# Splitting the issue of the first head half's K block loads between SyncE and ScalarE, and two buffers each for x1's rows and their normalised form

**Profiler page.** One profiled execution on the slowest core, in us unless ns is written; L12 is line 12 of the kernel. 1 busy time (PEld: TensorE's weight loads), 2 busy tenths in 40 slices (PEclk: granted clock), 3 DMA queues, 4 the chain that ended last, 5 costly groups with the idle time before them and its releaser, 6 DMA issues. The chain is left out here.

```text
span 1901.1 us, 58602 instructions
## 1 busy us (share of the span) xinstructions
PE 1552.0 (82%) x22400; PEld 1149.7 (60%) x22400; DVE 1267.1 (67%) x3941; ACT 800.1 (42%) x1727; POOL 1024.4 (54%) x1401
## 2 busy tenths in 40 slices
PE   3677888888978888888888888871399999999997
PEld 2466666666766666666666667661264665566465
DVE  3465866857768668577586686665676777677641
ACT  1444545545555455455554554441123322322331
POOL 8345746648467475575574755452214633643564
PEclk9788988889989889898888898785599999999999
DMA  1223223333333333333323333223103312311320
GB/s 39 79 80 83 84 78 105 101 84 86 100 94 86 83 96 105 80 89 95 105 85 86 97 106 81 87 83 131 45 11 102 98 39 86 111 53 65 104 67 22
DMA packets 124490, 157.39 MB, mean 83 GB/s; under 512 B 32816, under 2 KB 99392, under 8 KB 122048
## 3 DMA queue, kind: packets, MB, share of 16 engines
q1 hardware_dynamic: 116032, 128.65, 23.6%
q0 software_dynamic: 8192, 25.17, 4.4%
HBM read 86.36 MB, written 50.59 MB: 72 GB/s over the span
## 5 line engine op out<-in xcount | busy, mean ns | idle before, releaser
L1104 POOL TENSOR_TENSOR FS<-S,frow 32x512 f32<-32x512 f32 x256 | 301.5, 1178 | 208.4 <-DVE S L1299 171.1
L1763 PE MATMUL e_hp<-e_ht,e_w_sb 128*128 128x512 f32 x512 | 245.8, 623 | 14.5 <-ACT e_ht L1806 10.1
L1299 DVE TENSOR_TENSOR S<-s,FS 32x512 f32<-32x512 f32 x256 | 175.7, 686 | 117.3 <-PE s L630 112.5
L1111 POOL TENSOR_TENSOR rs<-ve,mhalf 128x1 f32<-128x1 f32 x192 | 104.9, 547 | 238.3 <-DVE ve L1319 227.1
L1776 PE MATMUL e_op<-e_w_sb,e_h 128*128 128x256 f32 x1024 | 232.7, 384 | 0.0
L1776 PEld LDWEIGHTS e_op<-e_w_sb,e_h 128*128 128x128 f32 x1024 | 189.8, 190 | 26.7 <-issue 0.5
L1075 POOL TENSOR_TENSOR rn<-ssq,mhalf 128x32 f32<-128x32 f32 x32 | 180.5, 5640 | 23.2 <-DVE ssq L1175 23.1
L1763 PEld LDWEIGHTS e_hp<-e_ht,e_w_sb 128*128 128x128 f32 x512 | 90.9, 194 | 101.4 <-issue 98.9
L1815 ACT ACTIVATE e_h<-e_hp,e_b_sb 128x512 f32<-128x512 f32 x128 | 87.8, 687 | 144.5 <-PE e_hp L1763 144.2
L1828 ACT ACTIVATE e_fin<-e_yb,e_shift,e_rs 128x256 f32<-128x256 f32 x64 | 38.3, 599 | 230.1 <-POOL e_shift L1667 230.1
L491 PE MATMUL ring<-w_kv,xr 128*128 128x512 f32 x256 | 119.2, 610 | 19.2 <-DVE w_o L1164 18.3
(11 more groups left out here) (212 smaller groups left out, 3425.7 us busy)
## 6 DMA issues: line engine op xcount, KB each, us to landing
p_d<-stage SPq DMA_DIRECT2D x16, 1024.0 KB, 5.2
PB<-p_d SPq DMA_DIRECT2D x256, 64.0 KB
e_w_sb<-in_L_ffn_w SPq DMA_DIRECT2D x16, 1024.0 KB, 7.4
xr<-in_xt SPq DMA_DIRECT2D x32, 256.0 KB, 3.4
bd<-kc SPq DMA_DIRECT2D x256, 32.0 KB, 2.0
LL<-kq SPq DMA_DIRECT2D x256, 32.0 KB, 2.0
xg<-in_xt SPq DMA_DIRECT2D x32, 256.0 KB, 4.0
inverse_d<-stage SPq DMA_DIRECT2D x32, 256.0 KB, 3.2
```

The costliest lines, as they stand in the source:

```text
L1104: g_.tensor_tensor(FS[own, :, :], st, frow[own, m % 2, :, c].unsqueeze(2).to_broadcast([32, 32, 16]), ALU.mult).then_inc(s_fs, 1)
L1111: g_.tensor_tensor(rs[:, i:i + 1], ve[:, i:i + 1], mhalf[:, 0:1], ALU.pow).then_inc(s_rs[i], 1)
L1299: last = TT_(st, gn, fs, ALU.add)
L1763: last = nc.tensor.matmul(hp[n % 2][:, :], w1_sb[:, par, k, f * P:(f + 1) * P], ht[:, k, th * 512:(th + 1) * 512], start=(k == 0), stop=(k ...
```

**Timings so far.**

| what | value |
|---|---|
| median of 3 executions | 1910.15 us (1903.79 to 1921.28) |
| the profiled execution | 1902.87 us, its span 1901.1 us |
| granted clock of TensorE, mean | 0.887 of full speed |
| TensorE matmul busy | 1552.0 us (82%) |
| VectorE busy | 1267.1 us (67%) |
| GpSimd busy | 1024.4 us (54%) |
| ScalarE busy | 800.1 us (42%) |
| loads of K blocks, 256 of 32 KB | 589 ns median to issue one, 2.0 us median from issue to landing |
| TensorE idle before `gram`, whole span | 55.4 us, put down to the loads of K blocks |
| attention stage | until about 1180 us; the experts' stage fills the rest |

**Task.**

```python
def step(S, inp):                       # per token, per sequence and head
    qt, kt, vt, at, gkt = inp
    Sp = S * jnp.exp(gkt)[..., None]
    u = jnp.einsum('bhk,bhkv->bhv', at, Sp) + vt
    S = Sp + jnp.einsum('bhk,bhv->bhkv', kt, u)
    o = jnp.einsum('bhk,bhkv->bhv', qt, S)
    return (S, o)
...
q = silu(x @ Wq); k = l2norm(silu(x @ Wk)); v = silu(x @ Wv)
log_f = log_sigmoid(x @ Wf); gamma = -sigmoid(x @ Wgamma); a = k * gamma * exp(log_f)
out = dplr_delta_rule(q, k, v, a, log_f) * sigmoid(x @ Wg1 @ Wg2)
attn = (layernorm(out) * norm_w) @ Wo
x1 = layernorm(x + attn)                # stored as "x1r"
xh = layernorm(x1)                      # "xh"; scores = (xh*g + b) @ centroids.T choose the expert
y = layernorm(x1 + experts(x1))         # the second stage, which the change leaves alone
```

**Patch.** Of the eight loads of K blocks of head half 0, SyncE issues the first four and ScalarE the other four. ScalarE does so in gap 6, behind the sigmoids of the decays and ahead of its copies of the first two solved tiles; it waits there for the same solves that SyncE waits for. The tiles x1r and xh become pairs used in turn, with a semaphore of their own for each buffer's store, and ScalarE's waits before it writes them go back two rows of tiles and not one. The loads of half 1 are as before.

```diff
--- before.py
+++ after.py
@@ -213,8 +213,8 @@
         og = sb("og", [P, 4, D])
         ognt = sb("ognt", [P, KH, P])
         y = sb("y", [P, 2, D])
-        x1r = sb("x1r", [P, D])
-        xh = sb("xh", [P, D])
+        x1r = sb("x1r", [P, 2, D])
+        xh = sb("xh", [P, 2, D])
         nt = sb("nt", [P, KH, P])
         sc_sb = sb("sc_sb", [P, 4, 8])
         stats = sb("stats", [P, 3, 6])
@@ -301,8 +301,8 @@
         s_ntc = sem("norm_affine")
         s_scr = sem("scores_summed")
         s_scc = sem("scores_copied")
-        s_x1st = sem("x1_stored")
-        s_xhst = sem("xh_stored")
+        s_x1st = [sem(f"x1_stored{i}") for i in range(2)]
+        s_xhst = [sem(f"xh_stored{i}") for i in range(2)]
         s_scst = [sem(f"scores_stored{i}") for i in range(4)]
 
         copied = dict(kv=s_kvs, q=s_qs, fg=s_sig, kt=s_kd, gram=s_ge, coef=s_cc, fw=s_n, bt=s_tt, bp=s_pt, ts=s_ll,
@@ -369,7 +369,7 @@
                     sp.wait_ge(s_ts, 4 * m - 2 + 2 * hg)
                 elif not hg:
                     sp.wait_ge(s_zero, 5)
-                for h in range(8):
+                for h in range(8 if hg else 4):
                     sp.dma_start(bd[16 * h:16 * h + 16, hg, h, :], kc[16 * h:16 * h + 16, hg, :]).then_inc(s_kb[hg], 16)
 
             def load_q_rows(m):
@@ -444,11 +444,11 @@
                 i = tile(gap, 10)
                 if i is not None:
                     sp.wait_ge(s_x1, i + 1)
-                    sp.dma_start(rows(x1_rows, i), x1r[:, :]).then_inc(s_x1st, 16)
+                    sp.dma_start(rows(x1_rows, i), x1r[:, i % 2, :]).then_inc(s_x1st[i % 2], 16)
                 i = tile(gap, 12)
                 if i is not None:
                     sp.wait_ge(s_xh, i + 1)
-                    sp.dma_start(rows(xh_rows, i), xh[:, :]).then_inc(s_xhst, 16)
+                    sp.dma_start(rows(xh_rows, i), xh[:, i % 2, :]).then_inc(s_xhst[i % 2], 16)
                 i = tile(gap, 15)
                 if i is not None:
                     sp.wait_ge(s_scc, i + 1)
@@ -468,8 +468,9 @@
                 m = on(gap, 12)
                 if m is not None:
                     store_inverse(m)
-            sp.wait_ge(s_x1st, 16 * NU)
-            sp.wait_ge(s_xhst, 16 * NU)
+            for i in range(2):
+                sp.wait_ge(s_x1st[i], 8 * NU)
+                sp.wait_ge(s_xhst[i], 8 * NU)
             for i in range(4):
                 sp.wait_ge(s_scst[i], 16 * NB)
@@ -690,7 +691,7 @@
                 pe.wait_ge(s_xh, w + 1)
                 bank_free("nt", w)
                 for k in range(KH):
-                    last = nc.tensor.transpose(bank("nt", w)[:, k * P:(k + 1) * P], xh[:, k * P:(k + 1) * P], ident[:, :])
+                    last = nc.tensor.transpose(bank("nt", w)[:, k * P:(k + 1) * P], xh[:, w % 2, k * P:(k + 1) * P], ident[:, :])
                 last.then_inc(s_nt, 1)
 
             def score(w):
@@ -837,6 +838,16 @@
                              src[:, ul].rearrange("p g (q e t) -> p g e t q", q=4, e=2), ACT.Copy)
                 last.then_inc(s_kd, 1)
 
+            def load_some_k_blocks(m):
+
+                act.wait_ge(s_kd, 2 * m + 2)
+                if m:
+                    act.wait_ge(s_ts, 4 * m - 2)
+                else:
+                    act.wait_ge(s_zero, 5)
+                for h in range(4, 8):
+                    nc.scalar.dma_start(bd[16 * h:16 * h + 16, 0, h, :], kc[16 * h:16 * h + 16, 0, :]).then_inc(s_kb[0], 16)
+
             def copy_gram(m, hg, uh):
                 i = 4 * m + 2 * hg + uh
                 act.wait_ge(s_gram, i + 1)
@@ -921,14 +932,16 @@
                 A(ognt[:, :, :], bank("tr", w)[:, 0:D].rearrange("p (k n) -> p k n", k=KH), ACT.Copy).then_inc(s_ogc, 1)
 
             def normalise_x1(w):
-                act.wait_ge(s_x1st, 16 * w)
-                act.wait_ge(s_xh, w)
-                normalise(w, 1, x1r[:, :], y[:, w % 2, :]).then_inc(s_x1, 1)
+                if w >= 2:
+                    act.wait_ge(s_x1st[w % 2], 16 * (w // 2))
+                    act.wait_ge(s_xh, w - 1)
+                normalise(w, 1, x1r[:, w % 2, :], y[:, w % 2, :]).then_inc(s_x1, 1)
 
             def normalise_xh(w):
-                act.wait_ge(s_nt, w)
-                act.wait_ge(s_xhst, 16 * w)
-                normalise(w, 2, xh[:, :], x1r[:, :]).then_inc(s_xh, 1)
+                if w >= 2:
+                    act.wait_ge(s_nt, w - 1)
+                    act.wait_ge(s_xhst[w % 2], 16 * (w // 2))
+                normalise(w, 2, xh[:, w % 2, :], x1r[:, w % 2, :]).then_inc(s_xh, 1)
 
             def copy_scores(w):
                 act.wait_ge(s_scr, w + 1)
@@ -999,6 +1012,7 @@
                 m = on(gap, 6)
                 if m is not None:
                     sigmoids(m)
+                    load_some_k_blocks(m)
                 m = on(gap, 14)
                 if m is not None:
                     copy_solved(4 * m)
@@ -1365,7 +1379,7 @@
                     moments(i, 1, y[:, i % 2, :], s_y)
                 i = tile(gap, 10)
                 if i is not None:
-                    moments(i, 2, x1r[:, :], s_x1)
+                    moments(i, 2, x1r[:, i % 2, :], s_x1)
                 for g, uh in ((2, 0), (4, 1)):
                     m = on(gap, g)
                     if m is not None:
```

**Effect.** Run time went down by 2.8%.

The changed kernel takes 1851.89 us (median of 4, 1849.84 to 1856.01) against 1908.05 us for the kernel before beside it (1903.79 to 1921.28). The ratio is 0.9721, with a 95% interval from 0.9686 to 0.9756: 53 us, or 2.8%, faster.

The account below looks back on a forecast made before the run. The prediction took TensorE's wait for half 0's K blocks, about 3.1 us per block, as the bound. Saving about 2.5 to 3 us in 16 blocks, 40 to 48 us less some loss, gave 1870 us, range 1845 to 1906 us.

Parts of the forecast that it names:

- The wait that goes: Attention stage, before half 0's grams: with four issues off SyncE, nearly the whole 3.1 us wait per block goes.
- The clock: Half 0's grams after the wait: 3.65 us against 1.99 later; up to 1.7 us more may come back.
- The limit: SyncE's loads of half 1 move forward by only 2.8 us; a shift much over 3 us meets a new wait.
- ScalarE's price: Four issues, about 2.4 to 2.8 us, before ScalarE's copies: out projection slips under 1 us, at no cost.
- The second buffers: Second buffers of x1r and xh: take away waits the trace doesn't show; counted as nothing.
- The sum: Attention stage: about 2.5 to 3 us in 16 blocks, 40 to 48 us, less some loss: 1870 us.
- some loss: Deduction from the 40 to 48 us gain for waits that take the old one's place; no size given.
- The forecast's rival: ScalarE's issues over 1 us each or slowing SyncE's inverse-block loads: gain gone, about 1930 us; slower by over 1%: 0.08.

**Why the prediction was right, and where its sum fell short.**

**The main cause.** TensorE works in a fixed order. Before the grams of the first head half (the products of keys and queries within a chunk) it stood still in each block until SyncE's eight loads of K blocks had been issued one after the other and had landed. Putting four of the issues on ScalarE took the wait for K blocks from 41.3 to 11.4 us between 200 and 1200 us, and the grams behind it from 3.65 to about 2 us, since the clock was no longer at half there. The split alone, with x1's rows and xh left in single buffers, took 1860.9 us against 1907.6 us (ratio 0.9746, 48 us), most of the 53 us of the whole change.

The split needs both of its effects. In one run SyncE was relieved of four other loads per block (p blocks, the scan's operands for the outputs), which ScalarE issued, so that K's blocks landed no earlier. The wait for K blocks stayed at 37.4 us, and with a ratio of 0.9899 (0.9857 to 0.9940) the time was not measurably below that of the kernel with the second buffers alone (0.9929, 0.9900 to 0.9958); the two ran on different chips, each with the kernel before beside it. In another K's blocks came early but SyncE was given four useless stores in their place. The kernel took 1885.5 us (ratio 0.9897), so that 34 of the 53 us were lost. Between 200 and 1200 us TensorE then waited 18.0 us at the matmuls that read p blocks and 14.9 us for x pairs (the rows of x for the next projections), which stand behind in SyncE's queue and cost 3.9 and 3.0 us in the changed kernel.

**The wait that goes: right.** The forecast said that nearly the whole 3.1 us per block would go, since the last load would land about when the solves end. It went from 3.05 to 0.43 us per block in ten blocks in the middle, for the first head half. "DMA: Bandwidth & Descriptors" of the Trainium skill says under "Issuing engines are not separate DMA queues" that starting transfers on several engines saves only the starting time of the sequencer, which it calls usually small beside the transfer. The traces agree that this time is what was saved, but here it is not small: eight issues took 5.66 us, and a load lands 2.0 us after its issue (median).

**The clock: seen, but not put into the sum.** The forecast noticed that the grams behind the wait took 3.65 us against 1.99 us for the same matmuls elsewhere, said that up to 1.7 us per block might come back, and left it out of its total of 2.5 to 3 us per block. It did come back: the grams took 3.3 to 3.7 us in ten blocks before and about 2 us after. In the block that the forecast was read from, the granted clock behind the wait was 0.50 (1.2 GHz), and it was 1.00 (2.4 GHz) at the grams after the change. "TensorE: Matmul & The Clock Gate" of the Trainium skill describes in "Part 1: The HAM clock gate" these two levels, set by how busy TensorE has been. The rows agree: the clock fell while TensorE stood still for 3.09 us, and rose again at 633.4 us, when it had worked without a pause since 625.28 us. The lower level reached further than the grams: of the 30 us stretch around the wait it took 6.6 us before and 1.0 us after, as a mean of ten blocks, and TensorE's busy time in the stretch fell by 1.79 us. A block in the middle became 4.1 us shorter (76.6 to 72.5) and not 2.5 to 3.

**The limit: right in kind, mostly wrong in place.** The forecast held that SyncE's later loads move forward by only 2.8 us and would be the next wait if TensorE's work moved by much over 3 us, and named the loads of the second head half. That SyncE's freed time is needed is shown by the 34 us that the useless stores cost. The loads that TensorE waited for with these stores were the p blocks and the x pairs, which come earlier in SyncE's order. In the changed kernel itself the new waits are small: that for the K blocks of the second half rose from 0.17 to 0.32 us per block, and those for p blocks and x pairs came to some 0.6 us.

**ScalarE's price: nearly right.** The forecast had the out projection slip by under 1 us, in front of a place where TensorE idles for x rows anyway, at no cost. The projection waited 1.08 us per block, and in three of ten blocks it also ran at the lower clock (1.7 to 2.05 us and not 1.1), while the wait for x rows fell from 1.44 to 0.10 us: one wait stands in for the other. With the four issues moved behind ScalarE's copies the old wait came back (17.1 us from 200 to 1200 us, where it was 17.3 before the change and 3.6 with it) and the new one went, and the time was 1848.7 us, 3 us below the changed kernel's median and with an interval of the ratio that overlaps its own.

**The second buffers: wrong.** The forecast counted nothing for them, because it saw no wait for the stores of x1r and xh. It rested on waits up to 1200 us and on a stage that ends at about 1180 us, while the stage's last matmul ends at 1296.3 us. From 1200 to 1300 us ScalarE waited 16.1 us for the stores of xh, and TensorE 10.0 us for ScalarE. The second buffers alone took 1893.9 us against 1907.6 us, 14 us less (ratio 0.9929, interval 0.9900 to 0.9958). Some 6 us of it, by the two traces, are these waits at the end of the stage. The other 8 lie in the middle; they go with less time at the lower clock (a mean granted clock of 0.890 to 0.894 in every execution, 0.883 to 0.889 before), and what brings that about is open. On top of the split the buffers are worth about 9 us by the medians and 5 us by the ratios (0.9721 against 0.9746), with intervals that overlap, so the times do not show whether they add to the split. The traces do in part: with the split alone ScalarE still waited 17.4 us for the stores of xh behind 1150 us, and in the changed kernel it does not.

**The sum.** Some 40 us were forecast (1870 us) and 53 us measured, inside the range that was given. That range, 1845 to 1906 us, is wide enough to hold the result with two terms at nothing that were not: the clock's share, about 1.8 us of TensorE's busy time in a block of the middle, and that of the buffers. The wait for K blocks, the forecast's only term, gave 2.5 us per block there, at the lower edge of its 2.5 to 3. Against the two stand the new waits for p blocks and x pairs, for which the sum took off only "some loss".

The forecast's rival, that ScalarE's issues take over 1 us each or slow SyncE's sixteen loads of inverse blocks, did not come about: in one block of the changed kernel the four issues took 2.60 us, and the sixteen took 12.04 us against 12.16 us before.

**What to carry to other kernels.**

Where one engine issues many small transfers in a row and the consumer needs the last of them, the issues are the latency: count them, and move some to an engine that has idle time at that moment, even if it must wait a little. Then look at what stands behind them in the same queue, because the gain lasts only as far as the next transfer comes forward too. A pause of TensorE costs more than its length when matmuls behind it run at half the clock, so put the difference between slow and fast rows of the same matmuls into the sum. And read the waits to the end of the stage: a wait for a store that is absent in the steady part can fill its tail.

**What the runs showed of the hardware.**

Two queues issuing at once hardly disturbed each other: ScalarE's four K block issues took 0.65 us each (2.60 / 4) while SyncE was issuing its sixteen loads of inverse blocks at 0.75 us each (12.04 / 16), against 0.76 us each (12.16 / 16) before. SyncE's four remaining K block issues took 0.76 us each (3.02 / 4), about the 0.71 us of before (5.66 / 8). This is one block of each kernel, and ScalarE's issues overlap with only the last 2.25 us of the sixteen (588.07 to 590.32 us).

A pause of the same length does not always cost the same. In ten blocks of the changed kernel TensorE waited 0.68 to 1.37 us before the out projection. Behind three of these waits (1.11, 1.26 and 1.10 us) the clock was at half and the projection took 1.7 to 2.05 us; behind the seven others it stayed at full speed and took 1.10 us. Before the change the pause before the grams was 2.06 to 3.51 us, and the clock fell in all ten blocks.

How long it stayed low went mostly with the moment of the fall and not with the length of the pause. In ten blocks each of the kernel before and of the kernel with the second buffers alone, it was back about 3.5 us after the fall in the 13 blocks where it had fallen at most 0.7 us before the grams began, or behind their start. In the seven where it fell 0.8 to 2.4 us before them it stayed low for about 10 us, in one for 7, with the same matmuls behind. In the one trace of the kernel with the second buffers whose p block loads ScalarE helps to issue this holds in most blocks, but it fell once 0.8 us before the grams and was low for 3.6 us, and twice 0.9 us behind their start and was low for 7. What sets the moment of the fall is open.
